# Router's norm from the sum's statistics, plain rows in the table, zero rows ahead of all tiles

### Which function is being tuned?

```python
x = _layernorm(residual_sum)              # ln of layer 3's attention sum
xn = _layernorm(x, g, b)                  # (x - mu) * rsqrt(var + 1e-5) * g + b
gates = softmax(clip(xn @ router_w.T))    # [tokens, 8], top 2 kept
for e in experts:                         # rows of expert e only
    h = silu(xn @ gate_w[e].T) * (xn @ up_w[e].T)
    y += share[:, e] * (h @ down_w[e].T)
out = _layernorm(2 * x + y)
...
```

### What does the change do?

The router's mean and root come from the statistics of the residual sum: its variance v gives `rr = (v * (1 + 1e-5) + 1e-10) ** -0.5`, which stands for both norms one after the other. The normalised token is written straight into the row that is scattered, without gamma and beta; these are applied where an expert's tile is turned. The layer's own normalisation moves behind the gates. The zero rows of both halves are sent before any tile is loaded, and the steps that end chunks 0 and 1 come three beats later.

```diff
-    "o3.tot", NORM_V.format("o3"), NORM_V.format("r3"), "r3.lg",
+    "o3.tot o3.bn o3.mv r3.ln r3.lg o3.ln",
-OUT3_SCALAR, OUT3_SCALAR_TURNS = words("xT r.xT exp row"), "0123010123012323"
-OUT3_VECTOR, OUT3_VECTOR_TURNS = words("tot ln r.ln lg gate"), "01012301230123012323"
-OUT3_GPSIMD, OUT3_GPSIMD_TURNS = words("rs r.rs row"), "010123230123"
+OUT3_SCALAR, OUT3_SCALAR_TURNS = words("xT r.xT row exp"), "0123010123012323"
+OUT3_VECTOR, OUT3_VECTOR_TURNS = words("tot r.ln lg gate ln"), "01012301230123230123"
+OUT3_GPSIMD, OUT3_GPSIMD_TURNS = words("row r.rs rs"), "010123230123"
...
-                    load(zeroed3, slots3[bass.ds(at, P)], zeros[:])
+                    load(zeroed3[part], slots3[bass.ds(at, P)], zeros[:])
+            for part in range(PARTS3):
                 for g in range(2 * part // PARTS3, 2 * (part + 1) // PARTS3):
                     sp.wait_ge(scattered3[g], 16 * NT)
-                sp.wait_ge(zeroed3, 16 * (1 + E * (part + 1)))
+                sp.wait_ge(zeroed3[part], 16 * (E + (part == 0)))
...
-                    if t == TILES + NTILE:
+                    if t == TILES + NTILE + 3:
                         rows_back(0)
...
-                        turn(c, lanes[c].A, lanes[c].xn, "r3.tr")
+                        turn(c, lanes[c].A, lanes[c].rows[:, 0, :, 0:D], "r3.tr")
...
-                        act.wait_ge(*PO.at(c, "r3.row"))
                         act.copy(L.rows[:, 1, :, 0:D], L.rows[:, 0, :, 0:D]).then_inc(*A.did(c, "r3.row"))
...
+                    elif step == "r.ln":
+                        vec.wait_ge(*PO.at(c, "r3.lrs"))
+                        for j in range(CT):
+                            t = vec.tensor_scalar(L.rows[:, 0, j, 0:D], L.tot[:, j, :], L.mv[:, j, 0:1], L.rr[:, j:j + 1], ALU.subtract, ALU.mult)
+                        t.then_inc(*V.did(c, "r3.ln"))
                     elif step == "ln":
                         normalised(c, L.tot, L.X, "o3")
-                        vec.wait_ge(*V.at(c, "o3.ln"))
-                        statistics(c, L.X, "r3")
-                    elif step == "r.ln":
-                        normalised(c, L.X, L.xn, "r3")
...
-                        vec.tensor_copy(xT3[t % 4], PS[:, 2 * (t % 4), 0:P]).then_inc(copied3, 1)
+                        vec.tensor_scalar(xT3[t % 4], PS[:, 2 * (t % 4), 0:P], lng[:, 0:1], lng[:, 1:2], ALU.mult, ALU.add).then_inc(copied3, 1)
...
-                    if step != "row":
-                        norm(c, "o3" if step == "rs" else "r3")
-                        continue
                     L = lanes[c]
-                    pool.wait_ge(*V.at(c, "r3.ln"))
-                    pool.tensor_tensor(L.rows[:, 0, :, 0:D], L.xn, lnr[:, 0].unsqueeze(1).broadcast_to([P, CT, D]), ALU.mult).then_inc(*PO.did(c, "r3.g"))
-                    pool.wait_ge(*PO.at(c, "r3.g"))
-                    pool.tensor_tensor(L.rows[:, 0, :, 0:D], L.rows[:, 0, :, 0:D], lnr[:, 1].unsqueeze(1).broadcast_to([P, CT, D]), ALU.add
-                                       ).then_inc(*PO.did(c, "r3.row"))
-                    pool.tensor_copy(L.rows[:, :, :, D + 1], token_rows[:, :, c * CT:(c + 1) * CT]).then_inc(*PO.did(c, "r3.id"))
+                    if step == "row":
+                        pool.wait_ge(*V.at(c, "o3.tot"))
+                        pool.tensor_copy(L.rows[:, :, :, D + 1], token_rows[:, :, c * CT:(c + 1) * CT]).then_inc(*PO.did(c, "r3.id"))
+                    elif step == "r.rs":
+                        pool.wait_ge(*V.at(c, "o3.mv"))
+                        pool.tensor_scalar(L.rr[:], L.mv[:, :, 1], 1.0 + 1e-5, 1e-10, ALU.mult, ALU.add).then_inc(*PO.did(c, "r3.lva"))
+                        pool.wait_ge(*PO.at(c, "r3.lva"))
+                        pool.tensor_tensor(L.rr[:], L.rr[:], mhalf[:, 0:CT], ALU.pow).then_inc(*PO.did(c, "r3.lrs"))
+                    else:
+                        norm(c, "o3")
```

More of the change, by code:

```diff
@@ L37 @@
 ALL3 = PARTS3 * TILES
-END_BEATS = {34: (0, "first"), 35: (0, "tot"), 36: (0, "statistics"), 38: (0, "normalised"),
-             39: (1, "first"), 40: (1, "tot"), 41: (1, "statistics"), 43: (1, "normalised")}
-END_TILES = {34: 0, 39: 1}
+END_BEATS = {37: (0, "first"), 38: (0, "tot"), 39: (0, "statistics"), 41: (0, "normalised"),
+             42: (1, "first"), 43: (1, "tot"), 44: (1, "statistics"), 46: (1, "normalised")}
+END_TILES = {37: 0, 42: 1}
 NTILE = 8
@@ L85 @@
     "m.va m.rs m.va2 m.rs2 m.lva m.lrs t.va t.rt t.rs t.s2 t.s1 t.va2 t.rt2 t.rs2 t.lva t.lrs o1.lva o1.lrs",
-    "x0.id x1.id cb.lva cb.lrs o2.xb o2.lva o2.lrs ch.xb ch.lva ch.lrs o3.xb o3.lva o3.lrs r3.lva r3.lrs r3.g r3.row r3.id r3.sh e.lva e.lrs"]))
+    "x0.id x1.id cb.lva cb.lrs o2.xb o2.lva o2.lrs ch.xb ch.lva ch.lrs o3.xb r3.id r3.lva r3.lrs o3.lva o3.lrs r3.sh e.lva e.lrs"]))
 TENSOR_STEPS = words(" ".join([
@@ L252, in __init__ @@
                 self.tail = at + 7680
+                self.rr = sb(f"rr{c}", [P, CT])
                 self.ss, self.va, self.rs, self.ssp = (sb(f"{n}{c}", [P, CT]) for n in ("ss", "va", "rs", "ssp"))
@@ L316, in build_program @@
         rw3, lng = sb("rw3", [P, E]), sb("lng", [P, 2])
-        lnr, steps3, upto, tile3 = sb("lnr", [P, 2, D]), sb("steps3", [P, 16]), sb("upto", [P, E, E]), sb("tile3", [P, 1 + PARTS3, TILES])
+        steps3, upto, tile3 = sb("steps3", [P, 16]), sb("upto", [P, E, E]), sb("tile3", [P, 1 + PARTS3, TILES])
         base3, share3, place3 = sb("base3", [P, 2 * PARTS3, E]), sb("share3", [P, 2, NT]), sb("place3", [P, 2, NT])
@@ L342, in build_program @@
             sem(n) for n in ("l2_in", "l2w_in", "l3_in", "l3w_in", "ffn3_in", "route3_in"))
-        zeroed3, scattered3 = sem("zeroed3"), [sem(f"scattered3_{g}") for g in range(2)]
+        zeroed3, scattered3 = [sem(f"zeroed3_{part}") for part in range(PARTS3)], [sem(f"scattered3_{g}") for g in range(2)]
         tile_in, returned3 = [sem(f"tile_in{i}") for i in range(NTILE)], [sem(f"returned3_{i}") for i in range(NTILE)]
@@ L523, in sync_program @@
             load(l3_in, lng[:], args["L3_ffn_ln"])
-            load(route3_in, lnr[:], args["L3_ffn_ln_rows"].unsqueeze(0).broadcast_to([P, 2, D]))
             for t, n in ((steps3, "c_steps"), (upto, "c_upto"), (tile3, "c_tiles"), (base3, "c_base")):
@@ L541, in sync_program @@
             load(zeroed, slots_x.rearrange("(p n) d -> p n d", p=P), zeros[:, 0:ROW].unsqueeze(1).broadcast_to([P, SLOTS // P, ROW]))
-            load(zeroed3, slots3[SLOTS3 - P:SLOTS3], zeros[:])
+            load(zeroed3[0], slots3[SLOTS3 - P:SLOTS3], zeros[:])
             load(zeroed, rows_y.rearrange("(p n) d -> p n d", p=P), zeros[:, 0:D].unsqueeze(1).broadcast_to([P, 2 * NT, D]))
@@ L1804, in gates3 @@
                 if g == 0:
-                    vec.wait_ge(route3_in, 16 * 5)
+                    vec.wait_ge(route3_in, 16 * 4)
                 vec.wait_ge(*T.at(WHOLE, tag + "pos"))
@@ L2082, in out_and_route3 @@
                     biased(c, "o3", b3o)
-                pool.wait_ge(route3_in, 16 * 5)
                 for step, c in taken(OUT3_GPSIMD, OUT3_GPSIMD_TURNS):
-                    if step != "row":
-                        norm(c, "o3" if step == "rs" else "r3")
-                        continue
                     L = lanes[c]
-                    pool.wait_ge(*V.at(c, "r3.ln"))
-                    pool.tensor_tensor(L.rows[:, 0, :, 0:D], L.xn, lnr[:, 0].unsqueeze(1).broadcast_to([P, CT, D]), ALU.mult).then_inc(*PO.did(c, "r3.g"))
-                    pool.wait_ge(*PO.at(c, "r3.g"))
-                    pool.tensor_tensor(L.rows[:, 0, :, 0:D], L.rows[:, 0, :, 0:D], lnr[:, 1].unsqueeze(1).broadcast_to([P, CT, D]), ALU.add
-                                       ).then_inc(*PO.did(c, "r3.row"))
-                    pool.tensor_copy(L.rows[:, :, :, D + 1], token_rows[:, :, c * CT:(c + 1) * CT]).then_inc(*PO.did(c, "r3.id"))
+                    if step == "row":
[8 more added lines that the diff above has]
+                        norm(c, "o3")
             def scatter3(g):
@@ L2256, in layout @@
     i = np.arange(P)
-    o["L3_ffn_ln_rows"] = np.ascontiguousarray(np.stack([a["L3_ffn_ln_gamma"], a["L3_ffn_ln_beta"]], 0))
     o["c_steps"] = np.tile(P * np.arange(16), (P, 1)).astype(f)
```

### Where does the old version spend its time?

The page is one execution under the profiler, slowest core; times in us unless marked ns, Lnnn a source line. Parts: engine busy times, 40 slices in busy tenths (PEclk is TensorE's granted clock), DMA queues, the critical chain, the costliest instruction groups (busy, mean ns, idle before and its releaser), DMA issues.

```text
span 1246.9 us, 18526 instructions
## 1 busy us (share of the span) xinstructions
PE 1011.8 (81%) x6392; PEld 509.7 (41%) x6453; DVE 791.9 (64%) x1575; ACT 627.5 (50%) x1249; POOL 390.4 (31%) x589
## 2 busy tenths in 40 slices
PE   5699889999666799268999998978999997329792
PEld 2366534444355566132333333853222223315451
DVE  5966777776451000798888873588888883934363
ACT  5665346665422344035677775733777775113340
POOL 7437610000127244410000002411111113576564
PEclk9799889999969799677999999886999999559896
DMA  5910334423401120243332200023332213031232
GB/s 146 168 45 1 119 118 141 135 87 111 135 16 36 56 66 15 71 122 120 111 110 87 81 31 1 1 89 113 118 123 97 79 34 102 3 84 56 68 96 69
DMA packets 95077, 101.60 MB, mean 81 GB/s; under 512 B 13016, under 2 KB 76311, under 8 KB 94903
## 3 DMA queue, kind: packets, MB, share of 16 engines
q1 hardware_dynamic: 82873, 89.41, 24.4%
q0 software_dynamic: 6432, 7.97, 2.2%
q10 hardware_dynamic: 5680, 3.04, 0.9%
HBM read 66.73 MB, written 38.09 MB: 84 GB/s over the span
## 4 chain that ended last, share of the span: by engine, by line
PE 58%; DVE 15%; POOL 8%; issue 7%; ACT 6%; DMA 4%; SPq 1%; POOLq 0%; another core or an unknown queue 0%; ACTq 0%; DVEq 0%
PE PS L817 13%; PE PS L801 12%; PE PS L774 8%; PE PS L623 4%; PE PS L628 3%; PE PS L925 3%; DVE negm L1479 3%; PE PS L804 3%; PE PS L919 2%; DVE X L1334 2%; PE PS L777 2%; POOL rows_y L2120 2%; ACT arena L1162 2%; PE PS L825 2%; ACT arena L1226 2%
## 5 line engine op out<-in xcount | busy, mean ns | idle before, releaser
L1479 DVE TENSOR_REDUCE negm<-PS 128x2 f32<-128x1024 f32 (+3 forms) x384 | 403.9, 1088 | 88.1 <-PE PS L774 43.0
L1162 ACT ACTIVATE arena<-PS 128x512 f32<-128x512 f32 (+3 forms) x768 | 362.0, 550 | 174.7 <-PE PS L804 116.2
L801 PE MATMUL PS<-arena 128*128 128x512 bf16 (+3 forms) x707 | 218.8, 360 | 10.2 <-ACT arena L1162 6.4
L817 PE MATMUL PS<-arena,VPAD 128*32 128x512 f32 (+3 forms) x1536 | 185.9, 555 | 0.1
L774 PE MATMUL PS<-arena 32*128 32x512 bf16 (+3 forms) x768 | 143.1, 372 | 22.6 <-DVE negm L1479 19.1
L2136 POOL CAST nmp<-negm 128x16 bf16<-128x16 f32 x48 | 9.3, 194 | 391.6 <-DVE negm L1479 258.2
L774 PEld LDWEIGHTS PS<-arena 32*128 32x128 bf16 x768 | 36.3, 91 | 211.9 <-DVE negm L1479 95.6
L801 PEld LDWEIGHTS PS<-arena 128*128 128x128 bf16 x768 | 69.5, 98 | 123.8 <-issue 52.8
L628 PEld LDWEIGHTS PS<-W,arena 128*128 128x128 f32 x672 | 84.9, 205 | 15.9 <-issue 6.8
L628 PE MATMUL PS<-W,arena 128*128 128x128 f32 x672 | 87.2, 291 | 4.6 <-DVE arena L1423 3.0
L623 PE MATMUL PS<-arena,W 128*128 128x512 f32 x144 | 83.0, 711 | 7.5 <-ACT arena L1087 4.9
(11 more groups left out here) (307 smaller groups left out, 1535.5 us busy)
## 6 DMA issues: line engine op xcount, KB each, us to landing
arena<-score_q SPq DMA_DIRECT2D x48, 288.0 KB
arena<-score_k SPq DMA_DIRECT2D x48, 288.0 KB
arena<-max_parts SPq DMA_DIRECT2D x48, 256.0 KB
max_parts<-arena SPq DMA_DIRECT2D x36, 256.0 KB, 2.7
score_k<-arena SPq DMA_DIRECT2D x36, 128.0 KB
score_q<-arena SPq DMA_DIRECT2D x12, 384.0 KB
arena<-rows_y SPq DMA_DIRECT2D x16, 256.0 KB, 4.3
arena<-slots SPq DMA_DIRECT2D x46, 65.0 KB, 1.8
```

The costliest lines, as they stand in the source:

```text
L801: mm = pe.matmul(PS[:, b, q0:S], OK[s][:, r, kt * P:(kt + 1) * P], OQ[s][:, r, q0:S], start=True, stop=True)
L817: mm = pe.matmul(PS[32 * r:32 * r + 32, 7, q0:S], VP[:, u, kt, r, :], PB[:, kt % 2, r, q0:S], start=(kt == 0), stop=True, skip_group_check ...
L1162: act.activation(PB[:, kt % 2, r, q0:S], PS[:, 4 + use % 3, q0:S], ACT.Exp, scale=slope(u % G, r) if o["slope"] else 1.0).then_inc(exped, 1)
L1479: vec.tensor_reduce(negm[:, u % 2, 2 * rp:2 * rp + 2, qt], PS[:, 2 * (use % 2):2 * (use % 2) + 2, 0:nk], AX.X, ALU.max, negate=True).then_ ...
```

### What were the times without the change?

| what | value |
|---|---|
| median of 3 runs | 1246.93 us |
| the profiled execution: own time, span | 1248.19 us, 1246.9 us |
| busy share of the span | PE 81%, DVE 64%, ACT 50%, POOL 31% |
| 1050 to 1110 us, busy | PE 19.7, DVE 46.2, ACT 9.0, POOL 35.8 of 60 us |
| 1110 to 1230 us, busy | PE 95.0, DVE 51.2, ACT 39.0, POOL 74.0 of 120 us |
| 1230 us to the end, busy | PE 0, DVE 7.3, ACT 0, POOL 4.2 of 17 us |
| granted TensorE clock | 0.894 over the span, 0.50 from 1070 to 1110 us |

### Did it help?

The kernel now needs 1.3% less time.

The kernel after takes 1231.18 us (median of 4 runs, 1227.78 to 1231.71) against 1246.68 us beside it: a ratio of 0.9869, interval 0.985 to 0.9888, so about 15.5 us, or 1.3%, are won. The profiled execution took 1231.71 us with a span of 1230.4 us.

A forecast was written before the change was run, and what follows sets the result against it. Two queues in a row set the time: VectorE to the first half's slots, then GpSimd's scatters and returns. First scatter 13.5 us earlier plus 3.1 us in tiles: 16.6 us, 1246.9 to about 1230.3; predicted 1230, range 1225 to 1236 us.

The forecast's parts named there:

- VectorE held by GpSimd's multiplies: Before the first scatter: interference from GpSimd's multiplies and adds lengthens VectorE's normalisations and gate steps; removing it wins 7.5 us.
- three other gate steps: VectorE's gates, first half: besides the subtract, three more steps lost 2.4 us between them while GpSimd's multiplies ran.
- Fewer rows on VectorE: VectorE before the first scatter: four second statistics removed (4.8 us), four normalisations moved behind all gates (4.3 us).
- new waits: Before the first scatter: VectorE waits for roots, some 1 us; ScalarE's exponential stands behind turned tokens, some 2 us.
- The layer's own normalisation moves into idle time: VectorE: four normalisations of 1.08 us move behind all gates into idle time, 4.3 us.
- The zero rows: Tile stage: part-1 zero rows held up loads; with eight tiles in hand GpSimd paused 1.97 and 2.64 us; 3.1 us won.
- The rival, a tile step stretched by the two-scalar copy: Tile returns: two-scalar copy or unpaused tiles add 0.4 us to each of 46, 18.4 us, about 1249 us; slower 0.02.

### Why was the prediction right?

**The main cause.** The kernel is 15.5 us faster because GpSimd's queue of 32 scatters and 46 tile returns, which sets the end, starts 14.1 us earlier (first residual sum to first scatter 37.16 us before, 23.08 us after) and loses 2.6 us less on its way (first to last return 98.13 and 95.50 us). Of the 14.1 us, 7.4 us come from taking GpSimd's multiplies and adds away, and 6.7 us from VectorE's shorter and reordered work. The first scatter follows VectorE's write of the places by 0.99 us before (from 1088.79 us) and 0.98 us after (from 1074.94 us), so the gain came through VectorE's queue, as forecast.

**VectorE held by GpSimd's multiplies, forecast 7.5 us.** With the multiplies and adds alone taken away, the second statistics left in, the way to the first scatter shortened from 37.16 to 29.77 us, 7.39 us, and the kernel took 1239.15 us against 1247.83. In the trace of before the gates' subtract ran from 1078.36 to 1079.56 us; GpSimd's multiply, begun at 1078.21 us, ended at 1079.48 us. The row's 1.20 us were a wait inside the row, and the brackets of a timeline, which hold only the time ahead of a row, don't show it. What gives it away is that the same step in the second half took 0.23 us. The three other gate steps of the forecast are these rows of VectorE's timeline of the kernel before; without the multiplies they took 0.17, 0.23 and 0.20 us:

```profile
1080.13 0.64 DVE L1785 TENSOR_SCALAR mk<-mk 128x8 f32<-128x8 f32 x1
...
1081.04 1.15 DVE L1789 TENSOR_TENSOR LG<-LG,mk 128x64 f32<-128x64 f32 x1
1082.22 1.20 DVE L1791 TENSOR_SCALAR LG<-LG 128x64 f32<-128x64 f32 x1
```

They lost 2.4 us, the subtract 1.0 us and the four normalisations 4.0 us (5.14 against 1.12 us): 7.4 us, the whole of what the way to the first scatter won. The rival reading, that these rows waited for the last root and the multiplies cost nothing, falls: the wait of 0.21 us for the root stayed without the multiplies.

The Trainium skill, "SBUF — State Buffer", section "Who interferes with whom", says that a VectorE instruction with two inputs in SBUF contends with a GpSimd instruction that reads SBUF, and not with one that only writes it. The gates' subtract agrees: it took 1.20 us beside the multiplies, and 0.23 us in a run that had GpSimd fill a buffer with zeros in their place, which only writes. That reading alone holds VectorE is not shown. In the kernel after, GpSimd computes a root from two small inputs, and one of VectorE's rows with two inputs falls inside it (GpSimd's timeline, then VectorE's):

```profile
1069.56 1.01 POOL L1922 TENSOR_TENSOR rs<-va,mhalf 128x4 f32<-128x4 f32 x1
```

```profile
1069.86 0.23 DVE L1765 TENSOR_TENSOR M<-LG,mk 128x64 f32<-128x64 f32 x1
```

It kept its 0.23 us, although the root ran on until 1070.57 us. So here multiplies over 128x512 elements held VectorE, and a root over 128x4 that also reads did not.

**Fewer rows on VectorE, forecast 9.1 us less 3 us of new waits.** The forecast took away the second statistics and put four normalisations behind the gates. From the kernel before without the multiplies to the kernel after with the second half's zero rows sent late, the way to the first scatter fell from 29.77 to 23.09 us, 6.68 us against the forecast 6.1. The new waits were a little shorter than forecast: for roots 0.37, 0.25, 0.17 and 0.25 us in place of 0.21 us, for the exponential 1.78 us in place of 0.32, together 2.3 us. Taken from 9.1 us that leaves 6.8 us.

**The layer's own normalisation moves into idle time.** It did: 16 rows in 4.18 us from 1089.20 us on, and VectorE then idles 7.0 us until the first tile is turned. It is off the path.

**The zero rows, forecast 3.1 us.** Measured from first to last return: 2.63 us between the two traces, 2.78 us when the zero rows alone were moved in the kernel before, and 2.39 us when they alone were put back in the kernel after. The mechanism is the one forecast: SyncE's queue in the kernel before shows the loads stopping from 1161.03 to 1169.62 us, 8.6 us, and eight tiles in hand shrink that to two short pauses of GpSimd, 1.97 us at the 21st return and 2.64 us at the 22nd.

```profile
1111.87 49.16 SPq L429 DMA_DIRECT2D arena<-slots  x23
1161.53 6.14 SPq L429 DMA_DIRECT2D slots<-zeros  x8
1169.62 12.84 SPq L429 DMA_DIRECT2D arena<-slots  x9
```

```profile
1174.45 1.00 POOL L2120 DMA_INDIRECT rows_y<-arena,name  x1 [1.97 <-DVE arena L1882]
```

The size was a little high because the forecast counted the second pause in full: 1.56 of its 2.64 us stay when the zero rows go first, 0.8 us more than at an ordinary return. The two pauses make up 2.3 of the 2.63 us; where the other 0.3 us lie is not known.

**The rival, a tile step stretched by the two-scalar copy, priced at 46 times 0.4 us.** It did not come. The copy grew from 0.29 to 0.41 us, and the returns still come 2.01 us apart: first to last return took 95.35 us with the plain copy and all zero rows first, and 95.50 us in the kernel after, where 46 times 0.12 us would be 5.5 us. GpSimd's steps, not VectorE's, set the pace.

**The sum.** 14.1 + 2.6 = 16.7 us against the forecast 13.5 + 3.1 = 16.6 (its terms, 7.5 + 9.1 less 3, make 13.6). That the total is so close is in part luck: 0.6 us too little was forecast ahead of the first scatter and 0.5 us too much behind it, and the two misses cancel. The profiled executions differ by 16.5 us, the medians by 15.5 us. Why the medians differ by 1 us less isn't shown; executions of the kernel before alone ranged from 1245.54 to 1251.59 us.

### What carries over to other kernels?

Compare equal instructions across a trace: a row that is several times as long as its twin can hide a wait that no bracket reports, and the other engine's row that ends with it names a suspect. Taking that row away shows whether it is the holder. When one engine's queue paces the end, price a change by how much earlier that queue starts and how many of its pauses go; a hold of the loads is worth only the part that the tiles in hand don't cover. Where the parts of a change cost a few microseconds in a long kernel, measure stretches between fixed rows of the traces, since the start of the part that changed can differ by more than that from trace to trace (6.4 us here).

### What did the runs show of the hardware that was not expected?

- Fills of 128x512 zeros on GpSimd, put where the multiplies had been, did not hold VectorE's normalisations: 1.21 us for four beside the fills, 1.12 us with neither, 5.14 us beside multiplies and adds that read two tensors. The same section of "SBUF — State Buffer" in the Trainium skill says that one-input instructions of this kind, when they run in a two-port mode, and GpSimd's instructions block each other for a whole instruction. Here the multiplies held them and the fills did not; whether these rows run in that mode, no run here shows. GpSimd's roots of 128x4, 1.01 us each, did not hold them either: the four that began at 1063.77 us in the kernel after took 1.12 us beside a root that ran from 1064.09 to 1065.10 us. What in the multiplies holds VectorE, the reading or its size, stays open.
- 16 normalisations beside GpSimd's scatters took 4.18 us, 0.26 us each, and the scatters beside them 0.97 to 1.01 us, as elsewhere: neither slowed the other.
- At the 22nd return a pause of 1.56 us in place of 0.77 stays in both kernels that send the zero rows first. The profile names no releaser for it; its cause stays open.
